# Setting up the split weights before the first step: one reduction, and copies moved between engines

**Profile.** One profiled execution on the slowest core, in us unless ns is written; L12 is line 12 of the kernel. 1 busy time (PEld: TensorE's weight loads), 2 busy tenths in 40 slices (PEclk: granted clock), 3 DMA queues, 4 the chain that ended last, 5 costly groups with the idle time before them and its releaser, 6 DMA issues.

```text
span 1593.0 us, 94522 instructions
## 1 busy us (share of the span) xinstructions
PE 1229.8 (77%) x33045; PEld 1066.5 (67%) x33045; DVE 1435.7 (90%) x12198; ACT 1214.9 (76%) x8065; POOL 1173.8 (74%) x3842
## 2 busy tenths in 40 slices
PE   3777777788777777777787777777777777777876
PEld 3666666666666666666666666666666666666665
DVE  7899999999999999988999999999899999999997
ACT  3777777777777777777777777777777777777776
POOL 2777777777777777777777777777777777777775
DMA  1000000000000000000000000000000000000000
GB/s 48 4 17 17 17 8 13 17 17 17 17 4 17 17 17 17 8 13 17 17 17 17 4 17 16 17 17 5 16 17 17 17 17 4 17 17 17 10 5 15
DMA packets 9751, 23.90 MB, mean 15 GB/s; under 512 B 548, under 2 KB 552, under 8 KB 9272
## 3 DMA queue, kind: packets, MB, share of 16 engines
q1 hardware_dynamic: 9272, 17.86, 4.3%
HBM read 9.47 MB, written 8.39 MB: 11 GB/s over the span
## 4 chain that ended last, share of the span: by engine, by line
DVE 65%; ACT 26%; issue 8%; DMA 0%; PE 0%; POOL 0%; DVEq 0%
ACT t_hilo L302 16%; DVE pre L494 15%; DVE t_hilo L470 12%; DVE rough L502 11%; DVE tf_ps L485 5%; ACT tf_ps L305 4%; DVE q_all L465 4%; DVE r_new L498 3%; DVE tf_ps L483 3%; DVE q_raw L512 3%; DVE y_nat L521 2%; DVE q_ps L512 2%; DVE t_lo_top L470 2%; ACT hd L290 1%; ACT q_v L297 1%
## 5 line engine op out<-in xcount | busy, mean ns | idle before, releaser
L242 PE MATMUL g_ps<-t_hilo,w_lo 128*128 128x16 f16 x12288 | 576.1, 176 | 152.1 <-ACT t_hilo L302 143.7
L242 PEld LDWEIGHTS g_ps<-t_hilo,w_lo 128*128 128x128 f16 x12288 | 473.5, 105 | 229.4 <-ACT t_hilo L302 224.6
L302 ACT ACTIVATE t_hilo<-rough 128x32 f16<-128x32 f32 x2048 | 409.3, 227 | 266.8 <-DVE rough L502 192.7
L247 PE MATMUL g_ps<-t_hilo,w_hi 128*128 128x32 f16 x12288 | 506.3, 189 | 0.0
L247 PEld LDWEIGHTS g_ps<-t_hilo,w_hi 128*128 128x128 f16 x12288 | 410.0, 105 | 7.8
L242 PE MATMUL g_ps_odd<-t_hilo,w_lo 128*128 128x16 f16 x4096 | 260.1, 177 | 187.2 <-ACT t_hilo L302 183.3
L470 DVE CUSTOM_DVE_ANT_1 t_hilo<-tf_ps,t_hilo 128x32 f16<-128x32 f32 x2048 | 307.6, 188 | 100.2 <-ACT tf_ps L305 33.3
L242 PEld LDWEIGHTS g_ps_odd<-t_hilo,w_lo 128*128 128x128 f16 x4096 | 189.0, 106 | 263.9 <-ACT t_hilo L302 263.9
L502 DVE SCALAR_TENSOR_TENSOR rough<-g_ps,pre 128x32 f32<-128x32 f32 x1536 | 269.2, 190 | 2.9 <-PE g_ps L247 0.6
L494 DVE SCALAR_TENSOR_TENSOR pre<-tf_ps,base 128x32 f32<-128x32 f32 x1536 | 220.0, 184 | 19.0 <-DVE tf_ps L485 0.4
L413 POOL TENSOR_SCALAR r<-r_new,r_bounds 128x64 f32<-128x64 f32 x255 | 99.3, 390 | 176.9 <-DVE r_new L498 176.9
(11 more groups left out here) (83 smaller groups left out, 2478.8 us busy)
## 6 DMA issues: line engine op xcount, KB each, us to landing
x_nat<-in_x SPq DMA_DIRECT2D x32, 256.0 KB
out<-y_nat SPq DMA_DIRECT2D x32, 256.0 KB
c_nat<-in_L_cond_coupling SPq DMA_DIRECT2D x1, 1024.0 KB, 5.6
cond_nat<-in_cond SPq DMA_DIRECT2D x1, 32.0 KB, 5.3
bias_nat<-in_L_cond_bias SPq DMA_DIRECT2D x1, 2.0 KB
```

Source lines behind the costliest of these rows:

```text
L242: return pe.matmul(g_ps(n, j // HJ)[:, j % HJ, 1, :], w_lo[:, k, j * P:(j + 1) * P], t_hilo[n % 2][:, k, 0, :], start=(j % HJ == 0 and k = ...
L247: return pe.matmul(g_ps(n, j // HJ)[:, j % HJ, :, :], w_hi[:, k, j * P:(j + 1) * P], t_hilo[n % 2][:, k, :, :], start=False, stop=(k == J ...
L302: act.activation(t_hi(n, h), half(rough, h), ACT.Tanh, scale=one_over_s).then_inc(th_ready[h], 1)
```

**Timings so far.**

| | before |
|---|---|
| median of 3 runs (lowest to highest) | 1594.85 us (1594.59 to 1596.12) |
| the profiled execution: its time, its span | 1595.07 us, 1593.0 us |
| VectorE busy | 1435.7 us (90%) |
| TensorE matmuls, weight loads busy | 1229.8 us, 1066.5 us |
| ScalarE busy | 1214.9 us (76%) |
| GpSimd busy | 1173.8 us (74%) |
| span from 0 to 26 us: VectorE, ScalarE busy | 17.30 us, 2.47 us |
| span from 1500 to 1506 us: VectorE, ScalarE busy | 5.56 us, 4.67 us |

**Task.**

```python
def _derivative(q, p, drive, coupling, bias):
    i_couple = jnp.tanh(q) @ coupling.T
    dq = q - q ** 3 / 3.0 - p + drive + i_couple + bias
    dp = EPSILON * (q + ALPHA - BETA * p)
    return (dq, dp)
# _rk4_step: four stages, q_next = q + DT / 6 * (dq1 + 2 dq2 + 2 dq3 + dq4), then clipped to +-20
(_, _), q_trace_tbn = jax.lax.scan(scan_fn, (q0, p0), drive_tbn)     # q0 = p0 = cond, drive = x
out = x + jnp.swapaxes(q_trace_tbn, 0, 1)
```

**Change tried.** One reduction takes the largest absolute value, where there were a maximum, a minimum and an operation to join them. VectorE makes the scales that ScalarE needs first, and signals them before it makes the bounds, the bias and the first state. ScalarE then makes `w_hi` and a copy of the block scaled 2048 times higher (`w_up`) from PSUM, both by a Copy with the scale in a register, and VectorE makes `w_lo` from these two in one operation a block. TensorE turns `x` after the second block of weights, not after the fourth. ScalarE makes `hd` of the first chunk after its eight copies. The loop is as it was.

```diff
-        w_scaled = sb("w_scaled", [P, N])
-        w_rest = sb("w_rest", [P, N])
+        w_up = [sb(f"w_up{i}", [P, N]) for i in range(2)]
...
-            for k in range(J):
+            def turn_weights(k):
                 if k >= 2:
-                    pe.wait_ge(weights_taken, k - 1)
+                    pe.wait_ge(weights_read, k - 1)
...
-            for j in range(J):
-                turn_x(0, j)
+            for k in range(J):
+                turn_weights(k)
+                if k == 1:
+                    for j in range(J):
+                        turn_x(0, j)
             pe.wait_ge(weights_taken, J)
...
             act.wait_ge(scales_ready, 1)
-            one_over_s, s_h = act.alloc_register("one_over_s"), act.alloc_register("s_h")
+            s_h, s_h_up = act.alloc_register("s_h"), act.alloc_register("s_h_up")
+            one_over_s = act.alloc_register("one_over_s")
+            act.reg_load(s_h, scales[0:1, 1:2].bitcast(u32))
+            act.reg_load(s_h_up, scales[0:1, 2:3].bitcast(u32))
             act.reg_load(one_over_s, scales[0:1, 0:1].bitcast(u32))
-            act.reg_load(s_h, scales[0:1, 1:2].bitcast(u32))
+
+            for k in range(J):
+                act.wait_ge(weights_turned, k + 1)
+                act.activation(w_hi[:, k, :], wt_ps[k % 2], ACT.Copy, scale=s_h).then_inc(w_hi_ready, 1)
+                if k >= 2:
+                    act.wait_ge(weights_taken, k - 1)
+                act.activation(w_up[k % 2][:, :], wt_ps[k % 2], ACT.Copy, scale=s_h_up).then_inc(weights_read, 1)
 
             def take_x(c, j):
                 if j == 0:
                     act.wait_ge(x_turned, J * (c + 1))
+                    if c == 0:
+                        act.wait_ge(bias_ready, 1)
...
-            link(dve.tensor_reduce(c_top[:, 0:1], c_nat[:, :, :], AX.XY, ALU.max))
-            link(dve.tensor_reduce(c_top[:, 1:2], c_nat[:, :, :], AX.XY, ALU.min))
-            dve.scalar_tensor_tensor(c_top[:, 2:3], c_top[:, 1:2], -1.0, c_top[:, 0:1], ALU.mult,
-                                     ALU.max).then_inc(top_of_rows, 1)
+            dve.tensor_reduce(c_top[:, 2:3], c_nat[:, :, :], AX.XY, ALU.max,
+                              apply_absolute_value=True).then_inc(top_of_rows, 1)
...
-            link(dve.tensor_scalar(scales[:, 1:2], s_up[:, :], H, None, ALU.mult))
-            link(dve.tensor_scalar(q_top[:, :], s_up[:, :], CLAMP, None, ALU.mult))
-            link(dve.tensor_scalar(r_bounds[:, 0:1], s_up[:, :], H * (CLAMP + P0), None, ALU.mult))
-            link(dve.tensor_scalar(r_bounds[:, 1:2], s_up[:, :], -H * (CLAMP - P0), None, ALU.mult))
+            dve.tensor_scalar(scales[:, 1:2], s_up[:, :], H, None, ALU.mult)
+            dve.tensor_scalar(scales[:, 2:3], s_up[:, :], H * LO, None, ALU.mult)
+            link(dve.tensor_copy(scales[:, 0:1], inv_s[:, :]))
+            dve.tensor_scalar(q_top[:, :], s_up[:, :], CLAMP, None, ALU.mult).then_inc(scales_ready, 1)
+            dve.tensor_scalar(r_bounds[:, 0:1], s_up[:, :], H * (CLAMP + P0), None, ALU.mult)
+            dve.tensor_scalar(r_bounds[:, 1:2], s_up[:, :], -H * (CLAMP - P0), None, ALU.mult)
             dve.wait_ge(setup_turned, 1)
             link(dve.tensor_scalar(bias_less[:, :], setup_ps[:, F:F + J], -P0, None, ALU.add))
-            link(dve.tensor_scalar(bias_h[:, :], bias_less[:, :], scales[:, 1:2], None, ALU.mult))
-            dve.tensor_copy(scales[:, 0:1], inv_s[:, :]).then_inc(scales_ready, 1)
+            dve.tensor_scalar(bias_h[:, :], bias_less[:, :], scales[:, 1:2], None, ALU.mult).then_inc(bias_ready, 1)
...
             for k in range(J):
-                dve.wait_ge(weights_turned, k + 1)
-                link(dve.tensor_scalar(w_scaled[:, :], wt_ps[k % 2], H, s_up[:, 0:1], ALU.mult, ALU.mult))
-                link(dve.tensor_copy(w_hi[:, k, :], w_scaled[:, :]))
-                link(dve.scalar_tensor_tensor(w_rest[:, :], w_hi[:, k, :], -1.0, w_scaled[:, :], ALU.mult, ALU.add))
-                dve.tensor_scalar(w_lo[:, k, :], w_rest[:, :], LO, None, ALU.mult).then_inc(weights_taken, 1)
-                dve.wait_ge(weights_taken, k + 1)
+                dve.wait_ge(w_hi_ready, k + 1)
+                dve.wait_ge(weights_read, k + 1)
+                dve.scalar_tensor_tensor(w_lo[:, k, :], w_hi[:, k, :], -LO, w_up[k % 2][:, :], ALU.mult,
+                                         ALU.add).then_inc(weights_taken, 1)
```

More of the change, by code:

```diff
@@ L101, in build @@
         s_up = sb("s_up", [P, 1])
-        scales = sb("scales", [P, 2])
+        scales = sb("scales", [P, 3])
         q_top = sb("q_top", [P, 1])
@@ L149, in build @@
         setup_turned, scales_ready = sem("setup_turned"), sem("scales_ready")
+        w_hi_ready, weights_read, bias_ready = sem("w_hi_ready"), sem("weights_read"), sem("bias_ready")
         x_in, y_stored = [sem(f"x_in{i}") for i in range(3)], [sem(f"y_stored{i}") for i in range(2)]
```

**Estimate beforehand.** The prediction took one serial chain before the loop, up to the first tanh at 25.95 us, to set the end. 11.7 + 5.3 + 1.1 = 18.1 us put that tanh 7.8 us earlier: 1587.1 us, range 1585.2 to 1590.0.

**Outcome.** About level: a run takes 0.47% less time than it did.

| | before | after |
|---|---|---|
| median of 6 runs (lowest to highest) | 1594.76 us (1594.14 to 1596.12) | 1587.57 us (1587.05 to 1588.23) |
| ratio to before, 95% interval | | 0.9953 (0.9942 to 0.9964) |
| the profiled execution: its time, its span | 1595.07 us, 1593.0 us | 1587.05 us, 1584.8 us |
| first tanh of the loop | 25.95 us | 19.82 us |
| first to last clip of q (255 steps) | 32.45 to 1585.96 = 1553.51 us | 26.33 to 1577.75 = 1551.42 us |

The medians differ by 7.19 us. The first tanh comes 6.13 us earlier, and the remaining 1.06 us (2.09 us in this pair of profiled executions) were gained inside the loop, whose code was not changed.

A forecast was written before the change was run, and what follows sets the result against it.

The forecast's parts named there:

- The front part: Before the scales: one reduction (2.30 us) and the joining operation (0.17 us) go, 2.47 us, with VectorE back at about 9.9 us.
- The register loads: On ScalarE before its first copy: priced by no row, they put the start of the copies at 11.7 us, scales at 11.3.
- The copies: ScalarE's eight copies of 512 columns before the loop: 1.2 ns a column, about 0.66 us each overlapped, 5.3 us in all.
- The hd activations: On ScalarE, between the last copy and the first tanh: 1.14 us, hidden before, now in the chain.
- VectorE's one operation: In the weight split before the loop: about 0.7 us a block, hidden behind the two copies.
- TensorE's turns: In the weight split before the loop: hidden behind the two copies of a block.
- The delay of the first stage: At the first stage: a possible small delay of 0.1 to 0.3 us, since GpSimd gets hd late.
- the front start: Before the loop: VectorE back at the scales at about 9.9 us, after 2.47 us of removed work.
- the small operations: VectorE's four linked and four more until the signal, 0.15 to 0.19 us each, putting the scales at about 11.3 us.
- What the first tanh gains, the end should gain: The loop keeps its instructions, so the first tanh's gain of 7.8 us should reach the end whole.

**Why the prediction was right in its total and wrong in its parts.**

The prediction was 1587.1 us, from a first tanh 7.8 us earlier; measured were 1587.57 us and a first tanh 6.13 us earlier. That the total came so close is luck: the first tanh came 1.7 us later than forecast, and about 1 us of that came back from the loop, from which the prediction expected nothing. The main cause of the gain is the split of the weights moved to ScalarE and the scales made ahead of it: from the first small VectorE operation after the maximum over partitions to the first tanh the kernel before took 13.57 us (12.38 to 25.95) and the kernel after takes 7.64 us (12.18 to 19.82), 5.93 us less. With everything but the single reduction, the kernel took 1588.19 us, against 1594.53 us for the kernel before in the same round, and had its first tanh at 20.19 us; the whole change took 1587.57 us. No run took the split and the order of the scales apart.

**The front part failed.** The prediction counted 2.47 us for the reduction and the joining operation that go, and had VectorE back at the scales at 9.9 us. It was back at 12.18 us. The single reduction did take the forecast 2.30 us, and its result was ready at 8.45 us, but GpSimd's maximum over partitions started at 11.77 us, where it had started at 11.97 us before. The forecast read the 0.79 us between VectorE's signal and GpSimd in the kernel before as a delay that would follow the signal; in the light of the runs it was the end of GpSimd's own getting ready. The kernel before with the single reduction alone had its first tanh at 26.07 us against 25.95. An extra maximum over partitions that waits for no engine started only at 12.35 us, and the real one 0.38 us after it. With the maximum over partitions made by TensorE and VectorE and not by GpSimd, the first scale came at 11.03 us and the kernel took 1585.63 us. With the loads of x held back, GpSimd started at 9.55 us, so those loads lengthen its wait; by what path is open. The Trainium skill ("GPSIMD Engine Reference", section 2.1, Instruction dispatch) states that the first call of a freshly loaded kernel (the routine that GpSimd runs for a kind of instruction) waits for a load of instruction memory of about 6 us, with no instruction of its own in the profile. The traces agree in kind: the stretch before the first such instruction holds none of GpSimd's and is labelled only "issue". They show longer times: 10.60 us where GpSimd waited for no engine, and at most 7.83 us with the loads of x held back, of which it waited for its input until 1.05 us before the end. No trace shows a load itself, so what GpSimd waits for stays open.

**The register loads were undersized.** The prediction gave them 0.4 us, from the scales at 11.3 us to the first copy at 11.7. They took 0.48, 0.28 and 0.28 us and, with their gaps, 1.13 us from 13.44 to 14.57 us. Both forms of the kernel have register loads, but before they ran while ScalarE was idle.

**The copies were oversized, and that hid part of the miss.** The prediction took 1.2 ns a column from the difference of 32 and 64 columns, 0.66 us a copy and 5.3 us for eight. They took 0.49 us from start to start and 4.25 us in all, a wait of 0.23 us for TensorE included. On this the Trainium skill ("ScalarE: Activation LUTs", section What ACT_TABLE_LOAD costs) gives 186 ns and 0.833 ns a column for an activation whose scale and bias are immediate numbers, about 93 ns of it overlapped with the next. These copies have their scale in a register. An estimate by that page is 0.61 us for one copy and 0.52 us from start to start; the trace, with 0.60 and 0.49 us, is within 0.03 us of it.

**What held.** The hd activations stood between the last copy and the first tanh as forecast, at 1.00 us from their start to the first tanh (1.1 forecast), VectorE's one operation of 0.69 us a block and, but for a wait of 0.23 us, TensorE's turns hid behind the copies. The delay of the first stage, which the prediction called possible, did not come: from the first tanh to the first clip of q it is 6.50 us before and 6.51 us after.

**The sum.** Against the forecast first tanh at 18.1 us, the front start cost 2.28 us and the register loads 0.73 us more; the small operations cost 0.14 us less, the copies 1.05 us and the hd activations 0.1 us less. That gives 19.8 us, as measured.

**The loop was not neutral.** "What the first tanh gains, the end should gain" is the other step that failed, and the part that brought the total back to the forecast. By the medians 7.19 us were gained and 6.13 us of them before the loop. About 1 us came out of the 255 steps, which have the same instructions. Some steps take about 0.3 us more than the median of 6.06 us, with a gap on VectorE that nothing in the profile ends; 25 steps took over 6.17 us before and 19 after. With 14 idle-time memsets that give VectorE's stream about its old length, 26 steps did, the first eleven of them the same as before, the loop took 1552.98 us against 1551.42 us, and the kernel 1588.82 us. About 0.5 us of the 1.25 us between that kernel and the kernel after (1587.57 us) lies before the loop, so by the medians the loop's share is 0.7 us and by the profiled loops 1.6 us. The three profiled kernels with the same VectorE stream (the kernel after, the one with an extra maximum over partitions and the one with the loads of x held back) had loops of 1551.42, 1550.50 and 1550.50 us, so single executions alone scatter by 0.9 us. That the place in VectorE's stream sets which steps are long is shown: the operation that comes late is, in 23 of the 25 long steps before and 18 of the 19 after, the last of a group when all of VectorE's records are counted off by 64, and only some places of that record in a step cost time. What VectorE waits for there is not shown. The kernel before with only the single reduction shows that the loop can gain by itself: nothing gained in the setup, and a median of 1593.3 us against 1594.53 us (ratio 0.9991, 0.9982 to 1.0001), with a profiled loop of 1551.71 us against 1553.51 us.

**What to carry to other kernels.**

Before pricing what is removed ahead of another engine's first special instruction, ask whether that engine was waiting for it at all: an idle time labelled with the last signal can be a floor of the engine's own, here near 12 us, and a removed 2.5 us then turns into a wait. Moving a serial split to an engine that was idle, with the operands it needs made first, was worth 5.9 us; price that engine's register loads (1.1 us for three) and what it did unseen before (1.0 us). In a long unrolled loop, a change of about 0.1% can come from where the code lies alone (a few instructions more or fewer ahead of it), so read a small gain in the stretch where the change was made.

**What the runs showed of the hardware.**

- GpSimd's first maximum over partitions started between 11.77 and 12.35 us in six kernels, in five of them with its input ready anywhere from 8.38 to 11.19 us and in one with nothing to wait for, and at 9.55 us in the one kernel in which no data moved from 6 to 10 us. A second one, right behind the first, needed no such time.
- Unrolled steps of nearly equal work take 6.06 us in the median and 6.2 to 6.6 us in 18 to 26 of 255, often 23 steps apart, in places that moved with 14 memsets ahead of the loop. The late operation is nearly always the last of a group of 64 records of VectorE (23 of 25 long steps before, 18 of 19 after), and 23 steps hold 1280 records.
- TensorE's granted clock made no difference that the runs can tell. Two of the six runs of the kernel after had a mean granted clock of 0.504, so nearly the whole of them at the lower of the two levels (0.50, 1.2 GHz), and took 1588.23 and 1587.5 us; the four at 1.000 took 1587.05 to 1587.84 us. In the kernel without GpSimd's maximum over partitions, profiled at 0.504 (1.00 until 14 us, 0.50 from 15 us on), the matmuls with w_lo still took 176 ns in the mean, as in the kernel after at 1.000.
